# KAN feed-forward: projection and way out as three float32r products of two-part operands, z normalised by GpSimd

**Profile.** One profiled execution on the slowest core, in us unless ns is written; L12 is line 12 of the kernel. 1 busy time (PEld: TensorE's weight loads), 2 busy tenths in 40 slices (PEclk: granted clock), 3 DMA queues, 4 the chain that ended last, 5 costly groups with the idle time before them and its releaser, 6 DMA issues. The chain is left out here.

```text
span 1814.5 us, 34723 instructions; the slowest of 8 cores (1803.3 to 1814.5 us)
## 1 busy us (share of the span) xinstructions
PE 1494.2 (82%) x12526; PEld 1115.8 (61%) x12526; DVE 1269.1 (70%) x3191; ACT 1003.7 (55%) x2447; POOL 479.1 (26%) x649
## 2 busy tenths in 40 slices
PE   4698885769999799699997986799999966876767
PEld 2366774347787699577876885444444434765657
DVE  3774997569998565599885665388888815853854
ACT  3312430658878554488885442247777743852663
POOL 1262852054453000454540002100000014402310
PEclk9798896889999899899998997869999987988898
DMA  4000100021000100210001002412222102011000
GB/s 106 24 24 18 33 5 1 1 61 35 21 13 6 34 19 1 61 30 25 13 6 29 25 24 82 149 49 72 61 62 71 40 1 82 4 52 61 20 8 15
DMA packets 42858, 65.38 MB, mean 36 GB/s; under 512 B 8426, under 2 KB 26496, under 8 KB 41024
## 3 DMA queue, kind: packets, MB, share of 16 engines
q1 hardware_dynamic: 41472, 62.04, 11.8%
q0 software_dynamic: 288, 0.79, 0.2%
q10 hardware_dynamic: 928, 0.34, 0.1%
HBM read 51.78 MB, written 8.52 MB: 33 GB/s over the span
## 5 line engine op out<-in xcount | busy, mean ns | idle before, releaser
L2243 DVE TENSOR_REDUCE ah_mpart<-ah_ps_m 128x1 f32<-128x1024 f32 x192 | 228.2, 1217 | 54.0 <-PE ah_ps_m L2283 53.9
L2204 ACT ACTIVATE ah_pm<-ah_ps_s 128x512 f32<-128x512 f32 x384 | 204.6, 597 | 60.4 <-PE ah_ps_s L2301 56.0
L1329 POOL TENSOR_TENSOR wa_turned<-wa_by_cos,wa_by_sin 128x1024 f32<-128x1024 f32 x43 | 102.2, 2377 | 281.7 <-DVE wa_by_sin L1444 281.7
L2283 PE MATMUL ah_ps_m<-ah_k_st,ah_q_st 48*128 48x512 f32 x384 | 154.6, 482 | 26.0 <-DVE ah_mpart L2243 14.8
L1380 ACT ACTIVATE wa_pr<-wa_pr,wa_nmx 128x256 f32<-128x256 f32 x336 | 167.0, 509 | 7.8 <-DVE wa_nmx L1492 6.2
L2301 PEld LDWEIGHTS ah_ps_s<-ah_q_st,ah_k_st 50*128 50x128 f32 x512 | 82.7, 191 | 95.4 <-ACT ah_pm L2204 77.0
L2301 PE MATMUL ah_ps_s<-ah_q_st,ah_k_st 50*128 50x512 f32 (+1 forms) x512 | 137.6, 380 | 3.3 <-DMA ah_q_st<-ah_m2T 1.1
L1321 POOL TENSOR_TENSOR wa_rn<-wa_ssm,consts 128x16 f32<-128x16 f32 x43 | 126.7, 2946 | 3.6
L1398 ACT ACTIVATE wa_pT<-wa_ps_p 128x512 f32<-128x512 f32 x168 | 92.2, 597 | 61.0 <-PE wa_ps_p L1600 61.0
L1486 DVE CUSTOM_DVE_ANT_0 wa_pr<-wa_ps_s,wa_mask 128x256 f32<-128x256 f32 x336 | 121.8, 419 | 4.1 <-PE wa_ps_s L1651 3.8
L1600 PE MATMUL wa_ps_p<-identity,wa_pr 128*128 128x128 f32 x672 | 102.8, 288 | 23.0 <-ACT wa_pr L1389 17.4
(11 more groups left out here) (294 smaller groups left out, 4427.1 us busy)
## 6 DMA issues: line engine op xcount, KB each, us to landing
lw_stage<-in_l_w_dram SPq DMA_DIRECT2D x36, 256.0 KB, 3.5
ah_k_st<-k_parts SPq DMA_DIRECT2D x32, 256.0 KB
lw_stage<-in_l_wqkv_dram SPq DMA_DIRECT2D x24, 256.0 KB, 3.1
wa_table_in<-in_l_table_all_dram SPq DMA_DIRECT2D x32, 128.0 KB
k_parts<-ai_parts SPq DMA_DIRECT2D x16, 256.0 KB
ah_k_st<-k_parts SPq DMA_DIRECT2D x32, 128.0 KB
ah_q_st<-q_parts SPq DMA_DIRECT2D x32, 96.0 KB
late<-inner SPq DMA_DIRECT2D x42, 63.5 KB
```

What stands on the lines that cost most here:

```text
L1329: nc.gpsimd.tensor_tensor(turned[:, :, :], by_cos[:, :, :], by_sin[:, :, :], ALU.add).then_inc(sum_done, 1)
L2204: nc.scalar.activation(pm[:, i % RING * COLS:(i % RING + 1) * COLS], ps_s[i % 3][:, :], ACT.Exp, scale=DF ** -0.5).then_inc(p_ready, 1)
L2243: nc.vector.reduce_max(mpart[:, u, i // 2, i % 2:i % 2 + 1], ps_m[i % 2][:, :, :].rearrange("p a k -> p (a k)"), AX_X).then_inc(max_done, 1)
L2283: mm = nc.tensor.matmul(ps_m[i // 2 % 2][:, i % 2, :], q_st[MAX_ROWS, u, t * P:(t + 1) * P].bitcast(F32R), k_st[MAX_ROWS, u, ch * COLS:(ch ...
```

**Starting point.**

| | us |
|---|---|
| time, median of 3 runs (lowest to highest) | 1819.11 (1817.64 to 1824.33) |
| the profiled execution: time, span of its slowest core | 1816.31, 1814.5 |
| busy in the span: PE, DVE, ACT, POOL | 1494.2, 1269.1, 1003.7, 479.1 |
| first KAN stage: first relu, end of the last product outwards | 27.6, about 67 |
| second KAN stage: first relu, last VectorE sum into x ends | 317.6, 362.0 |
| one POOL TENSOR_TENSOR, 128x1024 f32 (L1329) | 2.377 |

**Reference program.**

```python
def _L0_ffn_ref(x, Win, bin_, W1, b1, W2, b2, Wout, bout):
    s = jnp.einsum('btd,dm->btm', x, Win) + bin_          # 256 -> 64
    h = jax.nn.relu(s[..., None] * W1 + b1)               # 16 per m
    g = jnp.einsum('btmh,mh->btm', h, W2) + b2            # 16 -> 1 per m
    out = jnp.einsum('btm,md->btd', g, Wout) + bout       # 64 -> 256
    return out

x = x + 0.5 * _L0_ffn_ref(_layernorm(x), ...)
x = x + _L0_attn_ref(_layernorm(x), ...)
x = x + 0.5 * _L0_ffn_ref(_layernorm(x), ...)
x = x + 0.5 * _L1_ffn_ref(_layernorm(x), ...)
x = x + _L1_attn_ref(_layernorm(x), ...)
x = x + 0.5 * _L1_ffn_ref(_layernorm(x), ...)
```

**Patch.** The projection and the way out take operands in two parts, high (the value rounded to float32r) and low (the rest), and sum three products: high x high, high x low, low x high (`PARTS_OF`). The parts of the weights are made once, at step 0: ScalarE the high one, VectorE the low one. zT and g are cut per group in the same way, by new stages `cut_z`, `high_g` and `cut_g`. z is now made by GpSimd, behind its two steps for the rstd. The whole weights live in memory that is freed after the first KAN stage.

```diff
+                def normalise(n, p):                       # gpsimd
+                    wait_reuse(pool, z_turned, n, 2)
+                    pool.wait_ge(stats.rstd, n + 1)
+                    for j in range(G):
+                        at = (n * G + j) * D
+                        nc.gpsimd.tensor_scalar(z[:, p, j, :], x[:, at:at + D], ln.mean_var[:, p, j, 0:1],
+                                                ln.rstd[:, p, j:j + 1], ALU.subtract, ALU.mult).then_inc(z_ready, 1)
+                pipeline(NG, 2, [(0, lambda n, p: ln_scale(nc, pool, ln, stats, consts, n, p)), (0, normalise)] +
...
                     dve.wait_ge(loaded, 16 * kan.LOADS)     # vector, prepare
+                    dve.wait_ge(weights_high, 2)
+                    nc.vector.tensor_tensor(win[1][:, :, :], kan.win[:, :, :], win[0][:, :, :], ALU.subtract).then_inc(weights_low, 1)
+                    nc.vector.tensor_tensor(wout[1][:, :], kan.wout[:, :], wout[0][:, :], ALU.subtract).then_inc(weights_low, 1)
...
-                def normalise(n, p):
-                    wait_reuse(dve, z_turned, n, 2)
-                    ln_apply(nc, dve, ln, stats, x, z, n, p, z_ready)
+                def cut_z(n, p):
+                    for k in range(KD):
+                        dve.wait_ge(zT_high, n * KD + k + 1)
+                        nc.vector.tensor_tensor(zT[1][:, p, k, :], ps_t[:, k, :], zT[0][:, p, k, :], ALU.subtract).then_inc(zT_low, 1)
...
                 def weigh(n, p):
-                    wait_reuse(dve, out_done, n, 2, 2)
+                    if n >= 2:
+                        dve.wait_ge(g_high, n - 1)
...
+                def cut_g(n, p):
+                    dve.wait_ge(g_high, n + 1)
+                    nc.vector.tensor_tensor(g_cut[1][:, p, :], g[:, p, :], g_cut[0][:, p, :], ALU.subtract).then_inc(g_low, 1)
...
                 def statistics(n, p):
+                    wait_reuse(dve, z_ready, n, 2, G)
...
-                pipeline(NG, 2, [(0, statistics), (0, prepare), (1, normalise), (2, out_bias), (3, weigh), (4, residual)] +
+                pipeline(NG, 2, [(0, statistics), (0, prepare), (2, cut_z), (2, out_bias), (3, weigh), (4, residual), (3, cut_g)] +
...
+                def cut_weights(n, p):                     # scalar
+                    act.wait_ge(loaded, 16 * kan.LOADS)
+                    nc.scalar.activation(win[0][:, :, :], kan.win[:, :, :], ACT.Identity).then_inc(weights_high, 1)
+                    nc.scalar.activation(wout[0][:, :], kan.wout[:, :], ACT.Identity).then_inc(weights_high, 1)
...
-                        nc.scalar.activation(zT[:, p, k, :], ps_t[:, k, :], ACT.Identity).then_inc(zT_ready, 1)
+                        nc.scalar.activation(zT[0][:, p, k, :], ps_t[:, k, :], ACT.Identity).then_inc(zT_high, 1)
+                def high_g(n, p):
+                    wait_reuse(act, out_done, n, 2, 2)
+                    act.wait_ge(g_step, n * STEPS + STEPS)
+                    nc.scalar.activation(g_cut[0][:, p, :], g[:, p, :], ACT.Identity).then_inc(g_high, 1)
...
-                pipeline(NG, 2, [(2, turned), (3, relus(0, HID)), (2, cut_bias)] +
+                pipeline(NG, 2, [(0, cut_weights), (2, turned), (3, relus(0, HID)), (3, high_g), (2, cut_bias)] +
...
-                    wait_reuse(pe, zT_ready, n, 1, KD)       # tensor, turn
+                    wait_reuse(pe, zT_low, n, 1, KD)
...
-                    pe.wait_ge(zT_ready, n * KD + KD)        # project
-                    for k in range(KD):
-                        last = nc.tensor.matmul(ps_s[:, p, :], win[:, k, :], zT[:, p, k, :],
-                                                start=(k == 0), stop=(k == KD - 1))
-                    last.then_inc(s_done, 1)
+                    pe.wait_ge(zT_low, n * KD + KD)
+                    add_products(nc, ps_s[:, p, :], [(win[i][:, k, :], zT[j][:, p, k, :])
+                                                     for k in range(KD) for i, j in PARTS_OF]).then_inc(s_done, 1)
...
-                    pe.wait_ge(g_step, n * STEPS + STEPS)    # outwards
+                    pe.wait_ge(g_low, n + 1)
...
-                        last = nc.tensor.matmul(ps_o[:, j // 2, (j % 2) * D:(j % 2 + 1) * D],
-                                                g[:, p, j * P:(j + 1) * P], wout[:, :], start=False, stop=(j % 2 == 1))
+                        for i, (a, b) in enumerate(PARTS_OF):
+                            last = nc.tensor.matmul(ps_o[:, j // 2, (j % 2) * D:(j % 2 + 1) * D],
+                                                    g_cut[a][:, p, j * P:(j + 1) * P], wout[b][:, :], start=False,
+                                                    stop=(j % 2 == 1 and i == 2))
```

More of the change, by code:

```diff
@@ L162, with __init__ @@
     LOADS = 6
-    def __init__(self, nc, c, c_early, w):
+    def __init__(self, nc, c, w):
+        self.nc, self.w = nc, w
         sb = lambda name, shape, dt=F32: c.enter_context(nc.sbuf_tensor("kan_" + name, shape, dt))
-        sb_early = lambda name, shape, dt=F32: c_early.enter_context(nc.sbuf_tensor("kan_" + name, shape, dt))
         NF, HID = self.NF, self.HID
-        self.win = sb("win", [P, KD, P])
-        self.wout = sb("wout", [P, D])
+        self.win_cut = [sb(f"win_{part}", [P, KD, P], F32R) for part in ("high", "low")]
+        self.wout_cut = [sb(f"wout_{part}", [P, D], F32R) for part in ("high", "low")]
         self.cols = sb("cols", [P, 2 + 3 * HID])
@@ L174, in __init__, with place_early @@
         self.ones = sb("ones", [NF, P], F32R)
+    def place_early(self, c_early):
+        nc, w = self.nc, self.w
+        sb_early = lambda name, shape, dt=F32: c_early.enter_context(nc.sbuf_tensor("kan_" + name, shape, dt))
+        NF = self.NF
+        self.win = sb_early("win", [P, KD, P])
+        self.wout = sb_early("wout", [P, D])
         self.b2_rows = sb_early("b2_rows", [NF, P])
@@ L194, in token_wise_kan @@
         ps = lambda name, n: c.enter_context(nc.psum_tensor(f"ff{Sems.phases}_{name}", [P, n, 512], F32))
-        win, wout, cols = kan.win, kan.wout, kan.cols
+        win, wout, cols = kan.win_cut, kan.wout_cut, kan.cols
         b_in, b_2 = cols[:, 0:1], cols[:, 1:2]
@@ L199, in token_wise_kan @@
         z = sb("kan_z", [P, 2, G, D])
-        zT = sb("kan_zT", [P, 2, KD, GT])
+        zT = [sb(f"kan_zT_{part}", [P, 2, KD, GT], F32R) for part in ("high", "low")]
         h = sb("kan_h", [P, HID, GT])
         g = sb("kan_g", [P, 2, GT])
+        g_cut = [sb(f"kan_g_{part}", [P, 2, GT], F32R) for part in ("high", "low")]
         ps_t, ps_s, ps_g, ps_o = ps("kan_pt", KD), ps("kan_ps", 2), ps("kan_pg", 2), ps("kan_po", 2)
@@ L209, in token_wise_kan @@
         stats = LnSems(S)
-        z_ready, z_turned, zT_ready = S("z_ready"), S("z_turned"), S("zT_ready")
+        weights_high, weights_low = S("weights_high"), S("weights_low")
+        z_ready, z_turned, zT_high, zT_low = S("z_ready"), S("z_turned"), S("zT_high"), S("zT_low")
         s_done, relu_done, g_begun, g_step = S("s_done"), S("relu_done"), S("g_begun"), S("g_step")
+        g_high, g_low = S("g_high"), S("g_low")
         out_done, x_done = S("out_done"), S("x_done")
@@ L234, in _ @@
                     nc.gpsimd.memset(kan.b2_rows[:, :], 1.0).then_inc(cleared, 1)
-                pipeline(NG, 2, [(0, lambda n, p: ln_scale(nc, pool, ln, stats, consts, n, p))] +
+                def normalise(n, p):
[6 more added lines that the diff above has]
+                pipeline(NG, 2, [(0, lambda n, p: ln_scale(nc, pool, ln, stats, consts, n, p)), (0, normalise)] +
                          ([(6, lambda n, p: enter.scale(pool, n, p))] if enter else []))(pool)
@@ L305, in _ @@
             def _(act):
+                def cut_weights(n, p):
+                    if not first_use(n):
+                        return
+                    act.wait_ge(loaded, 16 * kan.LOADS)
+                    nc.scalar.activation(win[0][:, :, :], kan.win[:, :, :], ACT.Identity).then_inc(weights_high, 1)
+                    nc.scalar.activation(wout[0][:, :], kan.wout[:, :], ACT.Identity).then_inc(weights_high, 1)
                 def turned(n, p):
@@ L361, in sum_bias @@
                     pe.wait_ge(rows_ready, 1)
-                    nc.tensor.matmul(ps_o[:, 1, 0:D], kan.b2_rows[:, :], wout[0:NF, :], start=True, stop=True).then_inc(bias_summed, 1)
+                    nc.tensor.matmul(ps_o[:, 1, 0:D], kan.b2_rows[:, :], kan.wout[0:NF, :], start=True, stop=True).then_inc(bias_summed, 1)
                 def project(n, p):
                     if first_use(n):
-                        pe.wait_ge(loaded, 16 * kan.LOADS)
+                        pe.wait_ge(weights_low, 2)
                     wait_reuse(pe, relu_done, n, 2, HID)
-                    pe.wait_ge(zT_ready, n * KD + KD)
-                    for k in range(KD):
-                        last = nc.tensor.matmul(ps_s[:, p, :], win[:, k, :], zT[:, p, k, :],
-                                                start=(k == 0), stop=(k == KD - 1))
```

(9 more changed lines are left out.)

**After the run.** Change in run time: +2.5%.

The changed kernel takes 1864.77 us (median of 6, 1859.74 to 1868.3) against 1818.76: slower, ratio 1.0247 (95% interval 1.0223 to 1.0271), 46 us. The forecast was 1836, range 1823 to 1848: the direction was right, the size less than half. The span of the profiled execution went from 1814.5 to 1866.5 us; its time was 1868.3 us.

What follows compares the result with a forecast made beforehand. The prediction took one group's chain in the two KAN stages as the bound, not an engine's busy share. It summed 2 x 8.3 + 4 = +20 us, took +17, and predicted 1836 us, range 1823 to 1848.

Steps and rivals of the forecast that it cites:

- TensorE's wait of 5.72 us ahead of turning group 3: Both KAN stages, weighing 0 to 1: GpSimd's z removes the wait, new waits replace it; 12 to 13 us against 13.3.
- Weighing 1 to 2: Both KAN stages: weighing no longer overlaps the next zT, projection and begin; 12 to 13 us against 7.3, +5.3.
- Weighing 2 to 3: Both KAN stages: relus starting 4.7 us after the weighing give about 7.6 us against 5.5, +2.
- Head of the stages: Before the first weighing: GpSimd's z and the low cut of zT cost +1 us in the first stage, +3 in the second.
- The two cuts of g at the end: End of each KAN stage: the high and low cuts of g add +1 us.
- The products are about even: Projection, per group: two float32 products at 2.5 us against six float32r ones at 6 x 0.475 = 2.85 us.
- Some slow-clock work may run faster: Whole sum: some work counted at the slow clock may run at the high clock, so +17 us instead of +20.
- The rival that the forecast named: Both stages: wait worth its whole 5.7 us plus slow work, cuts hide; 1809 us; faster by over 0.5% given 0.06.

**Why the forecast had the direction right and the size wrong.**

**Main cause.** The layer runs twice, in two KAN stages of four groups of rows; a weighing is VectorE's sum over the hidden units of one group. The change lost 19.0 and 19.7 us in these stages, and most of it because the new cuts stand in in-order programs between one group's weighing and the next group's work. ScalarE's high cut of g must wait for the finished weighing and holds back the next zT and the next relus; VectorE's low cut of zT comes behind the weighing and holds back TensorE's next turn (the transposition of z) and projection. Starts of weighings that had been 7.3 and 5.5 to 7.0 us apart became 13.3 and 11.3 us apart. GpSimd's slow z is the smaller cause: with z given back to VectorE and all cuts kept, the stages were still 17.8 and 12.8 us longer than before, 30.6 of the 38.7.

The order alone moves the time. With all the change's work kept and zT made and cut one step earlier, the kernel took 1851.3 us, 13.5 less. Without the cut of g and in the old order it took 1848.6 us, and two of the three intervals stayed at 13 us; the same work with zT made and cut one step earlier took 1823.5 us, 1.0002 times the kernel before on that chip (0.9982 to 1.0022), although the cut of zT, the float32r projection and GpSimd's z were still there. So the place of either cut is enough to keep groups apart: without the cut of zT, with that of g in its place, the intervals stayed at 11.3 to 13.5 us. For g the evidence is a step weaker: no run kept its cut and moved it. Its removal took 5.7 and 4.3 us from the last interval, where ScalarE's and VectorE's parts of it last 0.63 and 0.69 us, and the trace shows ScalarE's relus behind it. The Trainium skill, page "TensorE: Matmul & The Clock Gate", section "Architectural detail: the array is 16× 32×32, not 1× 128×128", says that ScalarE's and VectorE's queues are strict first-in first-out. The traces agree: ScalarE stood 7.34 us ahead of the high cut of g, which it made at 44.00 us, while the turned z behind it in its program had lain ready in PSUM since 34.1 us.

The step that failed by most is the price of the heads (from a stage's first statistics to its first weighing): 4 us were summed for both stages, 16 were measured. Next is the low clock of TensorE in the products ahead of the last weighing: 4 us more from weighing 2 to 3 were summed for both stages, 10 were measured. The steps of the forecast, one by one:

- *TensorE's wait of 5.72 us ahead of turning group 3 goes, but is replaced, so weighing 0 to 1 keeps its length.* Right: 14.0 us after, 13.4 and 13.8 before. The wait was real: with GpSimd's z as the only change this interval fell to 6.3 us.
- *Weighing 1 to 2 goes from 7.3 to 12 or 13 us, +5.3.* Right in mechanism, a little short: 13.3 us, +6.0.
- *Weighing 2 to 3 becomes about 7.6 us, +2.* Mechanism right, size wrong: 11.3 us, +5.8 and +4.3. The sum took the three diagonal products as following the third relu at once and at the high clock. TensorE had been idle for 3.17 us, and its six instructions took 5.46 us instead of 2.7. The granted clock of these products was 0.50, the level of 1.2 GHz, and that of the three stretches from 40 to 80 us 0.76, 0.74 and 0.74, a mix of the levels of 2.4 and 1.2 GHz. The Trainium skill, page "TensorE: Matmul & The Clock Gate", section "What's actually happening", has the clock halve for an idle TensorE; the trace shows it in these products. I had allowed for the low clock in the first intervals and taken it off the total.
- *Head of the stages: +1 and +3 us.* This is the largest miss: +6.6 and +9.4. GpSimd's time for z was taken as at least 2.4 us a group, from its 128x1024 tensor-tensor row of 2.377 us, and this bound went into the sum. Its tensor-scalar with two per-row operands takes 1.22 us for 128x256, 4.83 a group, against 0.40 a tile on VectorE. With rstd in the same queue z comes every 6.3 us, and turns 1 and 2 wait for it ahead of weighing 0. With z back on VectorE the second stage's head was 19.3 us instead of 27.5, the first's 30.4 instead of 32.8. So GpSimd's z is 8.2 of the 9.4 us in the second stage, but 2.4 of the 6.6 in the first. Of the rest there, the cut of zT, the float32r projection and the parts of the input weights carry 2.9 us: without them the first head was 29.9 us. These are medians of one execution each, and in the first stage the cores' heads lie up to 6 us apart.
- *The two cuts of g at the end: +1.* Wrong in sign, though small: -0.1 us. The shorter products outwards paid for them: on the slowest cores the last group's took 4.2 us from their start to the start of the last sum into x, against 5.5 before.
- *The products are about even.* They are cheaper than that. The rows that carried this were means over both clocks. A projection of one group at the high clock, before and after (start, duration, engine; of after the first and the last of the six products):
```profile
339.26 1.88 PE L371 MATMUL ff_kan_ps<-ff_kan_zT,kan_win 128*128 128x512 f32 x4
```
```profile
354.25 0.48 PE L1695 MATMUL ff_kan_ps<-ff_kan_zT_high,kan_win_high 128*128 128x512 f32 x1
...
355.50 0.40 PE L1695 MATMUL ff_kan_ps<-ff_kan_zT_high,kan_win_low 128*128 128x512 f32 x1
355.74 2.74 PE L425 MATMUL ff_kan_pg<-ff_kan_h,kan_diagonal 128*128 128x512 f32 x6
```
  From the first start to the next work on TensorE: 1.72 us for two float32 products (the next began at 340.98), 1.49 us for six of float32r (355.74 - 354.25). The gain is 0.23 us a group, on an engine that then waited.
- *Some slow-clock work may run faster, so 17 instead of 20.* Wrong direction: from the first relu of the first stage to its last product outwards the granted clock was 0.85 before and 0.76 after, on the slowest core of each.

The two stages together grew by 38.7 us. The terms of the forecast add up to 20.6 (2 x 8.3 + 4), written as 20. Of the 18 missing, 12 lie in the heads (16.0 against 4), 6.1 in weighing 2 to 3 (10.1 against 4), 1.4 in weighing 1 to 2 and 0.8 in weighing 0 to 1; the ends of the stages were 2.2 us cheaper than summed. The rival that the forecast named, that the wait was worth its whole length and the cuts hide, is half true. The wait was worth 7 us of the interval from weighing 0 to 1, of which GpSimd's late z gave back 2.6 us in the first stage and all in the second; and the cuts do not hide where they stand.

**Left open.** The whole kernel lost 46 us, the stages 39. The other 7 lie mostly in the untouched code: from the gather of the rows for the full attention to the end the profiled executions took 691.0 us before and 697.6 after (medians over cores). But the kernel without the cut of g and with zT cut one step earlier, which times like before, had 696.0 there, so single executions differ by nearly as much, and no run isolates this part. GpSimd's z as the only change made the stages 5.6 us shorter in the traces, and the time did not show it (ratio 1.0004, 0.9980 to 1.0027). What the low clock alone costs in the intervals was not separated from the waits that bring it.

**What to carry to other kernels.**

When an operand is to be cut in two, ask first where the cut stands in each engine's program, and what it waits for there. A 0.6 us step that waits for the end of another engine's long chain (here 4.1 us) takes everything behind it along, and its price is the overlap, 4 to 6 us a group here. With four groups more than half a stage is head and tail (43.8 of 82.5 us in the first stage of the change), so price the time to the first result as carefully as the steady interval, with the row of the very operation and shape on the very engine, and price TensorE's work behind each new wait at the low clock.

**What the hardware showed that I had not expected.**

- GpSimd's tensor-scalar with two per-row operands: 1214 to 1233 ns for 128x256 float32 in all 32 cases, three times VectorE's mean of 402, and half of what GpSimd takes for a tensor-tensor of four times the columns (2377 ns). The Trainium skill, page "GPSIMD Engine Reference", section "4.1 Engine selection", puts elementwise work on VectorE, with GpSimd about twice as slow for two inputs and near line rate for one; here, with one tensor input and two per-row operands, the factor is three, and the measurement decides.
- Three float32r products cost less than one float32 product of the same shape: 6 in 1.49 us against 2 in 1.72 us at 512 columns. At the low clock the starts of float32r products lie 0.43 us apart (349.31 and 349.74 in the second stage), at the high clock 0.23.
